# Forward transform on x as it came: row deviations in the transform matrix, x in a ring of eighths

### Which function is being tuned?

```python
# x: (4, 256, 256, 64) f32, b h w c
def _gn(v, G=32, eps=1e-5):          # v = x, so the "channels" of the groups are the 256 rows h
    B_, C_, H_, W_ = v.shape
    g = v.reshape(B_, G, C_ // G, H_, W_)          # 32 groups of 8 rows
    m = jnp.mean(g, axis=(2, 3, 4), keepdims=True)
    s = jnp.var(g, axis=(2, 3, 4), keepdims=True)
    return ((g - m) / jnp.sqrt(s + eps)).reshape(v.shape)

def layer(x_input):                  # x_input = _gn(x)
    x_in = jnp.transpose(x_input, (0, 3, 1, 2))
    x_dct = jnp.einsum('bchw,kw->bchk', x_in, MW)
    x_dct = jnp.einsum('bchw,kh->bckw', x_dct, MH)
    ...                              # attention in 8x8 blocks, convolutions: x_out
    x_out = jnp.einsum('bchw,nw->bchn', x_out, IW)
    x_out = jnp.einsum('bchw,nh->bcnw', x_out, IH)
    return jnp.transpose(x_out, (0, 2, 3, 1))

result = x + layer(_gn(x))
```

### What was edited?

ScalarE no longer normalises x. Once a batch's reciprocal deviation is known, ScalarE multiplies it into the rows of the transform matrix (dct_s, two operations a batch), and TensorE multiplies dct_s with x as it was loaded. The mean's part is a vector: four small matmuls of dct_s with the negated mean, doubled, give row_bias, which VectorE adds in the sum of left and right (scalar_tensor_tensor in place of tensor_tensor); in the difference it cancels. x_sb becomes a ring of nine parts of an eighth of a batch; a part is loaded when TensorE has read the part nine before it. VectorE's order is: sums of part n, statistics of part n + 8. y_sb is three buffers of one tile each, where it was two of two tiles; a tile is stored when its sums are done. The stage's loops over batches are written out.

```diff
+PART = 1024
+PARTS = COLS // PART
+PART_TILES = PART // BANK
+F_TILES = COLS // BANK
+F_SLOTS, Y_SLOTS, LEFT_KEPT = PARTS + 1, 3, 4
...
-        x_sb = sb("x_sb", [P, 2, 2, COLS])
-        xn = sb("xn", [P, 2, 2, 2, BANK])
-        y_sb = sb("y_sb", [P, 2, 2, 2, BATCH * BANK])
+        x_sb = sb("x_sb", [P, F_SLOTS, 2, 2, PART])
+        y_sb = sb("y_sb", [P, Y_SLOTS, 2, 2, BANK])
+        dct_s = sb("dct_s", [P, 2, 2, H])
...
             @block.sync
+                for t in range(B * F_TILES):
+                    b, col = t // F_TILES, t % F_TILES * BANK
+                    sp.wait_ge(right_used, 2 * t + 2)
+                    for m in range(2):
+                        sp.dma_start(y_rows[b, 1 + m * P:1 + (m + 1) * P, :, col:col + BANK],
+                                     y_sb[:, t % Y_SLOTS, m]).then_inc(y_stored[t % Y_SLOTS], 16)
...
             @block.gpsimd
-                        pool.wait_ge(xn_ready, b * XN_CREDIT + (q + 1) * 4 * TILES)
-                        for k in range(2):
-                            pool.dma_start(x_sb[:, k, :, q * QCOLS:(q + 1) * QCOLS],
-                                           x_view[b, :, k, :, q * QCOLS:(q + 1) * QCOLS]).then_inc(x_loaded[q], 16)
+                for n in range(B * PARTS):
+                    b, col = n // PARTS, n % PARTS * PART
+
+                    wait(pool, right_full, (n - F_SLOTS + 1) * 2 * PART_TILES)
+                    for k in range(2):
+                        pool.dma_start(x_sb[:, n % F_SLOTS, k], x_view[b, :, k, :, col:col + PART]
+                                       ).then_inc(x_loaded[n % F_SLOTS], 16)
...
             @block.vector
+                def row_stats(n):
+
+                    dve.wait_ge(x_loaded[n % F_SLOTS], n // F_SLOTS * 32 + 32)
                     for k in range(2):
                         for g in range(2):
+                            for t in range(PART_TILES):
+                                spot = g * (COLS // BANK) + n % PARTS * PART_TILES + t
+                                last = nc.vector.bn_stats(stats[:, k, spot, :],
+                                                          x_sb[:, n % F_SLOTS, k, g, t * BANK:(t + 1) * BANK])
...
+                    nc.vector.tensor_scalar(row_bias[:, b % 2, :], psum[:, 6, 8:10], 2.0, None, ALU.mult
+                                            ).then_inc(bias_ready, 1)
...
+                def add_sides(n):
...
+                    for t in range(n * PART_TILES, (n + 1) * PART_TILES):
+                        slot = t % Y_SLOTS
+                        wait(dve, y_stored[slot], t // Y_SLOTS * 32)
+                        for m in range(2):
...
+                            nc.vector.scalar_tensor_tensor(out=y_sb[:, slot, m, 0], in0=right,
+                                                           scalar=row_bias[:, b % 2, m:m + 1], in1=side,
+                                                           op0=ALU.add, op1=ALU.add)
+                            nc.vector.tensor_tensor(y_sb[:, slot, m, 1], side, right, ALU.subtract
+                                                    ).then_inc(right_used, 1)
...
+                for n in range(PARTS):
+                    row_stats(n)
+                group_stats(0)
+                for n in range(B * PARTS):
+                    add_sides(n)
+                    if n + PARTS < B * PARTS:
+                        row_stats(n + PARTS)
+                    if n % PARTS == PARTS - 1 and n + 1 < B * PARTS:
+                        group_stats(n // PARTS + 1)
...
             @block.scalar
-                                    nc.scalar.activation(
-                                        xn[:, t % 2, g, k, :], x_sb[:, k, g, bass.ds(q * QCOLS + t * BANK, BANK)],
-                                        ACT.Identity, bias=shift[:, k:k + 1], scale=rstd[:, k:k + 1]
-                                    ).then_inc(xn_ready, 1)
+                    for k in range(2):
+                        nc.scalar.activation(dct_s[:, b % 2, k, :], dct_h[:, k, :], ACT.Identity, scale=rstd[:, k:k + 1]
+                                             ).then_inc(scaled, 1)
...
             @block.tensor
+                    for m in range(2):
+                        for k in range(2):
+                            last = nc.tensor.matmul(psum[:, 6, 8 + m:9 + m], dct_s[:, b % 2, k, m * P:(m + 1) * P],
+                                                    neg_mean[:, k:k + 1], start=(k == 0), stop=(k == 1))
+                    last.then_inc(bias_full, 1)
...
                                 for k in range(2):
-                                    last = nc.tensor.matmul(psum[:, bank, :], dct_h[:, k, m * P:(m + 1) * P],
-                                                                xn[:, t % 2, g, k, :], start=(k == 0), stop=(k == 1))
+                                    last = nc.tensor.matmul(psum[:, bank, :], dct_s[:, b % 2, k, m * P:(m + 1) * P],
+                                                            x_sb[:, n % F_SLOTS, k, g, cols],
+                                                            start=(k == 0), stop=(k == 1))
```

More of the change, by code:

```diff
@@ L76, in sem @@
             return ctx.enter_context(nc.semaphore("f_" + name))
-        x_sb = sb("x_sb", [P, 2, 2, COLS])
-        xn = sb("xn", [P, 2, 2, 2, BANK])
-        left = sb("left", [P, 4, BANK])
-        y_sb = sb("y_sb", [P, 2, 2, 2, BATCH * BANK])
+        x_sb = sb("x_sb", [P, F_SLOTS, 2, 2, PART])
+        left = sb("left", [P, LEFT_KEPT, BANK])
+        y_sb = sb("y_sb", [P, Y_SLOTS, 2, 2, BANK])
         dct_h = sb("dct_h", [P, 2, H])
+        dct_s = sb("dct_s", [P, 2, 2, H])
         avg = sb("avg", [P, P])
@@ L87, in forward_phase @@
         group_mean = sb("group_mean", [P, 2])
+        neg_mean = sb("neg_mean", [P, 2])
         spread = sb("spread", [P, 2])
@@ L91, in forward_phase @@
         rstd = sb("rstd", [P, 2])
-        shift = sb("shift", [P, 2])
+        row_bias = sb("row_bias", [P, 2, 2])
         consts_loaded = sem("consts_loaded")
-        x_loaded = [sem(f"x_loaded{q}") for q in range(QUARTERS)]
+        x_loaded = [sem(f"x_loaded{i}") for i in range(F_SLOTS)]
         zeroed = sem("zeroed")
         stats_done = sem("stats_done")
+        aggregated = sem("aggregated")
         group_mm = sem("group_mm")
@@ L100, in forward_phase @@
         std_done = sem("std_done")
-        xn_ready = sem("xn_ready")
+        rstd_ready = sem("rstd_ready")
+        scaled = sem("scaled")
+        bias_full = sem("bias_full")
+        bias_ready = sem("bias_ready")
         left_full = sem("left_full")
-        left_ready = sem("left_ready")
+        left_kept = sem("left_kept")
         right_full = sem("right_full")
         right_used = sem("right_used")
-        y_stored = [sem(f"y_stored{i}") for i in range(2)]
+        y_stored = [sem(f"y_stored{i}") for i in range(Y_SLOTS)]
         pad_stored = sem("pad_stored")
@@ L109, in forward_phase, with wait @@
         y_rows = y_dram.rearrange("b h g w c -> b h g (w c)")
+        def wait(eng, sem_, value):
+            if value > 0:
+                eng.wait_ge(sem_, value)
         with nc.Block() as block:
@@ L120, in _ @@
                                      ).then_inc(pad_stored, 16)
[L121 to L130, removed]
+                for t in range(B * F_TILES):
[4 more added lines that the diff above has]
+                                     y_sb[:, t % Y_SLOTS, m]).then_inc(y_stored[t % Y_SLOTS], 16)
                 sp.wait_ge(pad_stored, 2 * B * 16)
-                for slot in range(2):
-                    sp.wait_ge(y_stored[slot], B * QUARTERS * 32 + 1)
+                for slot in range(Y_SLOTS):
+                    sp.wait_ge(y_stored[slot], len(range(slot, B * F_TILES, Y_SLOTS)) * 32)
             @block.gpsimd
             def _(pool):
-                with pool.Fori(0, B) as b:
-                    for q in range(QUARTERS):
-                        pool.wait_ge(xn_ready, b * XN_CREDIT + (q + 1) * 4 * TILES)
-                        for k in range(2):
-                            pool.dma_start(x_sb[:, k, :, q * QCOLS:(q + 1) * QCOLS],
-                                           x_view[b, :, k, :, q * QCOLS:(q + 1) * QCOLS]).then_inc(x_loaded[q], 16)
+                for n in range(B * PARTS):
[4 more added lines that the diff above has]
+                                       ).then_inc(x_loaded[n % F_SLOTS], 16)
             @block.vector
@@ L148, in _ @@
                 nc.vector.memset(eps[:], 1e-5).then_inc(zeroed, 1)
[L149 to L154, removed]
@@ L156, in row_stats @@
-                def row_stats(b, q):
-                    dve.wait_ge(x_loaded[q], b * 32 + 32)
+                def row_stats(n):
+                    dve.wait_ge(x_loaded[n % F_SLOTS], n // F_SLOTS * 32 + 32)
                     for k in range(2):
                         for g in range(2):
[L161 to L164, removed]
+                            for t in range(PART_TILES):
```

(104 more changed lines are left out.)

### What does the profiler show before the change?

The page is one execution under the profiler, slowest core; times in us unless marked ns, Lnnn a source line. Parts: engine busy times, 40 slices in busy tenths (PEclk is TensorE's granted clock), DMA queues, the critical chain, the costliest instruction groups (busy, mean ns, idle before and its releaser), DMA issues. The chain is left out here.

```text
span 4405.8 us, 160269 instructions
## 1 busy us (share of the span) xinstructions
PE 3775.9 (86%) x69392; PEld 2408.5 (55%) x69392; DVE 2700.5 (61%) x3200; ACT 2390.9 (54%) x3721; POOL 1593.0 (36%) x1125
## 2 busy tenths in 40 slices
PE   4788767888998898898889988988888898879998
PEld 1334335666666666666666666666666666533333
DVE  5665425666666566666666556666566665746666
ACT  2445434666665666566656656665666566523332
POOL 0000001555454444455445445454454454510000
PEclk9899877999998989999989989989989899889999
DMA  5575331232222323232222222222322232179999
GB/s 237 228 305 228 152 106 36 46 67 46 63 48 60 63 46 65 46 65 49 56 55 55 60 53 56 55 55 51 63 46 65 46 67 56 31 273 404 404 404 365
DMA packets 738231, 515.08 MB, mean 117 GB/s; under 512 B 610465, under 2 KB 612641, under 8 KB 727329
## 3 DMA queue, kind: packets, MB, share of 16 engines
q1 hardware_dynamic: 694048, 370.88, 30.4%
q10 hardware_dynamic: 34816, 67.12, 3.9%
q0 software_dynamic: 8704, 67.11, 3.7%
HBM read 303.19 MB, written 201.85 MB: 115 GB/s over the span
## 5 line engine op out<-in xcount | busy, mean ns | idle before, releaser
L714 DVE SCALAR_TENSOR_TENSOR psum<-m_h,m_tap_w,psum 128x1024 f32<-128x1024 f32 x1024 | 1314.6, 1284 | 29.4
L718 DVE TENSOR_SCALAR psum<-m_h,m_tap_w 128x1024 f32<-128x1024 f32 x128 | 164.2, 1283 | 997.0 <-ACT m_xc L621 994.8
L526 POOL TENSOR_TENSOR m_hi<-m_hi,m_xc 128x1024 f32<-128x1024 f32 x128 | 303.0, 2367 | 764.0 <-ACT m_hi L581 764.0
L532 POOL TENSOR_TENSOR m_sq<-m_qk 128x512 f32<-128x512 f32 x256 | 266.0, 1039 | 754.9 <-ACT m_qk L609 754.9
L1057 PE MATMUL psum<-i_z_sb,i_idct_h 128*128 128x512 f32 x1024 | 456.9, 600 | 56.2 <-DMA i_z_sb<-z_dram 56.2
L275 PE MATMUL psum<-f_xn,f_dct_h 128*128 128x512 f32 x1024 | 448.6, 601 | 12.8 <-ACT f_xn L235 12.8
L609 ACT ACTIVATE m_qk<-psum 128x512 f32<-128x512 f32 x512 | 307.7, 601 | 186.9 <-PE psum L857 186.9
L857 PEld LDWEIGHTS psum<-m_wqk,m_xd 64*128 64x128 f32 x4096 | 255.2, 191 | 221.0 <-ACT m_qk L609 142.3
L954 PEld LDWEIGHTS psum<-m_wp,m_probs 32*32 32x32 f32 x16384 | 246.5, 106 | 230.4 <-issue 229.2
L838 PE MATMUL psum<-m_dct_w,m_y_st 128*128 128x128 f32 x2560 | 318.9, 286 | 60.1 <-DMA m_y_st<-y_dram 34.4
L1057 PEld LDWEIGHTS psum<-i_z_sb,i_idct_h 128*128 128x128 f32 x1024 | 190.7, 191 | 322.3 <-issue 319.5
(11 more groups left out here) (87 smaller groups left out, 5960.6 us busy)
## 6 DMA issues: line engine op xcount, KB each, us to landing
m_y_st<-y_dram SPq DMA_DIRECT2D x256, 320.0 KB, 5.3
f_x_sb<-x POOLq DMA_DIRECT2D x32, 2048.0 KB, 15.4
y_dram<-f_y_sb SPq DMA_DIRECT2D x64, 1024.0 KB, 7.1
z_dram<-m_out SPq DMA_DIRECT2D x256, 256.0 KB, 3.8
i_z_sb<-z_dram SPq DMA_DIRECT2D x256, 256.0 KB, 11.4
i_x_sb<-x SPq DMA_DIRECT2D x128, 512.0 KB, 13.6
result<-i_o_sb ACTq DMA_DIRECT2D x128, 512.0 KB, 7.5
m_coef<-coef SPq DMA_DIRECT2D x32, 512.0 KB, 6.4
```

Of the source, the lines that this page charges most:

```text
L526: nc.gpsimd.tensor_tensor(part, part, xc[:, rows], ALU.add).then_inc(u_done, 1)
L714: nc.vector.scalar_tensor_tensor(out=conv_acc, in0=rows, scalar=tap_w[:, t:t + 1], in1=conv_acc, op0=ALU.mult, op1=ALU.add).then_inc(tap_s ...
```

### What were the times without the change?

| | |
|---|---|
| Median of three runs | 4405.76 us (4398.98 to 4413.0) |
| The profiled execution's own time | 4407.47 us |
| Its span | 4405.8 us |
| TensorE busy in the span | 3775.9 us (86%) |
| VectorE, ScalarE busy | 2700.5 us (61%), 2390.9 us (54%) |

### Faster or slower?

Run time went down by 0.78%.

The kernel took 4372.9 us (median of four runs, 4369.04 to 4378.39) against 4405.61 us before: a ratio of 0.9922, interval 0.9902 to 0.9943, that is 25 to 43 us less. The profiled execution took 4369.47 us, its span is 4367.7 us.

What follows compares the result with a forecast made beforehand. It took TensorE to bound the forward stage inside a batch, with time lost waiting for statistics between batches. Savings of 43, about 5 and 2 to 3 us made about 50 us less: 4354 us, range 4334 to 4374.

Steps and rivals of the forecast that it cites:

- The holes: Forward stage, between batches: 24 fewer statistics operations of 0.60 us in each wait, 14.3 us each, 43 us for three.
- What of the change does it: Forward stage: parts of an eighth and one spare part shorten the waits; dropping ScalarE's normalisation buys nothing inside a batch.
- Scaled matrix and bias against the first normalised tiles: Forward stage: scaled matrix and bias matmuls replace the wait for first normalised tiles, 12.8 us in all; taken as even.
- x in time: Forward stage loads: a part issued 13.7 us before batch end should arrive in time; 2 MB issues had landed in 15.4 us.
- the smaller transfers: Forward stage: late landings with three y buffers hold TensorE some 2.5 us per part, 80 us lost, about 4436 us; slower 0.02.
- The opening: First batch: statistics of an eighth, not of a quarter, remain after its last load; 8 x 0.60, about 5 us less.
- The last store: End of the forward stage: the last store is half as large, suggesting 2 to 3 us less.
- The matmuls: Forward stage: shorter holes may spare some matmuls at the lower clock; little counted for it.
- The sum: Whole kernel: the forward stage's terms together give about 50 us less, 4354 us.

### Why was the prediction right, and where its sum was off?

The kernel became faster because TensorE waits less between batches. In the forward stage, the first of three (the mix stage and the inverse stage follow), the next batch's transform can't begin before all its row statistics are done; at the end of a batch VectorE had 32 operations of them left and now has 8, and TensorE's wait for them fell from 22.3 to 8.1 us, three times. That is 42.5 us of the 45.2 us by which the forward stage became shorter.

- **The holes.** The prediction took 24 operations of 0.60 us out of each hole between a batch's last matmul and the next one's first, 43 us in all. Measured: holes of 27.55, 27.56 and 27.36 us became 13.36, 13.37 and 13.36 us, 42.4 us less. Right.
- **What of the change does it.** The prediction put it down to finer parts and one spare part, and gave the dropped normalisation nothing. With finer parts alone in the old kernel (x in eighths, y stored a tile at a time, ScalarE still normalising), the wait was 12.8 us and the forward stage 33.9 us shorter. With x read as it came but no spare part, the wait was 17.6 us, 4.49 us of it for x that could be loaded only after the batch's last matmuls. With the spare part it is 8.1 us. So the 178 us less work on ScalarE bought nothing by themselves; without the ninth buffer the new form was the slower one. Whether the old form would have done as well is open: with x in eighths its last part had landed by 172.96 us, before VectorE's last sum ended at 174.88 us, so another order of VectorE might have left 8 operations there too. That was not run.
- **Scaled matrix and bias against the first normalised tiles: even.** From the first averaging matmul to the next batch's first transform it is 198.32 to 203.56 = 5.24 us before and 182.49 to 187.72 = 5.23 us after. Right, but by luck: two effects cancel. The old stage with only its loops written out takes 198.63 to 203.28 = 4.65 us, so the scaled matrix and its bias cost 0.58 us more than the first normalised tiles, and the written-out loops gave as much back.
- **x in time.** A part of 2 MB, in two issues, landed in 9.6 us (median of an issue); the forecast needed less than about 15, and VectorE went from its last sum to the statistics without a wait. Right; the smaller transfers held nothing up.
- **The opening.** Forecast: about 5 us less, because after its last load the first batch has 8 statistics left and no longer 16. Measured: the first transform at 62.17 instead of 64.16 us, 2.0 us less. The statistics behind the last load did fall, from 9.59 to 4.84 us, 4.75 us less. Two terms that the prediction put at nothing took the rest. The last load came 1.4 us later: VectorE waits for each load of x, and its last group of statistics began at 48.67 instead of 47.28 us (at 48.36 us in the old kernel with the same eighths). VectorE's timeline before and then after:

```profile
47.28 9.59 DVE L162 BATCH_NORM_STATS2 f_stats<-f_x_sb 128x6 f32<-128x512 f32 x16 [0.32 <-DMA f_x_sb<-x]
```
```profile
48.67 4.84 DVE L161 BATCH_NORM_STATS2 f_stats<-f_x_sb 128x6 f32<-128x512 f32 x8 [0.27 <-DMA f_x_sb<-x]
```

  And 1.28 us went to a load of ScalarE's function table, which now stands behind ScalarE's wait for TensorE; with the loop it began at 1.35 us, long before. In the old kernel with its loops written out it stood behind that wait too, at 60.33 us. ScalarE's timeline after:

```profile
57.69 1.28 ACT L226 ACT_TABLE_LOAD   x1 [57.69 <-PE psum L245]
58.98 0.26 ACT L226 ACTIVATE f_std<-psum,f_eps 128x2 f32<-128x2 f32 x1
59.48 0.91 ACT L229 ACTIVATE f_dct_s<-f_dct_h,f_rstd 128x256 f32<-128x256 f32 x2 [0.23 <-DVE f_rstd L182]
```

  The Trainium skill, "ScalarE: Activation LUTs", section "What ACT_TABLE_LOAD costs", gives about 1283 ns for the load; the trace agrees with its 1.28 us. The further 1380 ns of drain that the section gives does not show behind the load: the activation began 1.29 us after the load did.
- **The last store.** Forecast 2 to 3 us less; TensorE's wait for the first y of the mix stage fell from 34.39 to 31.85 us, 2.5 us. Right.
- **The matmuls.** The four batches' matmuls took 450.3 instead of 448.6 us, 1.7 us more; shorter holes spared none at the lower clock.
- **The sum.** 42.4 + 2.0 + 2.5 - 1.7 = 45.2 us for the forward stage (the mix stage's first matmul at 584.43 instead of 629.66 us), against about 50. The step that failed most is one that the prediction took without saying it: that a stage with unchanged code takes unchanged time. The whole gained 32.7 us on one chip and 29.0 us on another, 12.5 and 16.7 us less than its forward stage. The time of 4372.9 us lies only 1.1 us inside the top of the stated range, 4334 to 4374; with the other chip's 29.0 us it would have lain just outside. That the range held is partly luck.

With the mix stage left out of both kernels, they differed by 42.8 us and their traces by 42.9: nothing is lost in the forward or the inverse stage. So what is missing is in the mix stage. In the profiled pair it took 8.1 us longer for the same 67329 matmuls, with TensorE busy 9.7 us longer and the other engines not; 661.7 us of it passed at the lower granted clock (0.5) before and 673.3 us after. The old kernel with its loops written out, which moves the mix stage's code, was no slower beyond its interval (4407.88 against 4405.98 us). When the mix stage of the new kernel was held back by 34.4 us with idle time, 27.3 us of that arrived by the medians. Over six runs, the less early the mix stage began, the less was missing (16.7 us at 45.7 us earlier, 1.7 us at none), though in four of them it lies within the interval. Chip by chip the single profiles point the same way: on the first chip the stage took 3269.5 us before and 3277.7 after; on another, 3270.2 us with the old loops written out, 3273.7 with the new kernel held back and 3274.3 without the spare part; on the one with the 29.0 us, 3268.9 us after, where an estimate from the kernel before's time (4395.55 us) gives a little under 3260. Why this stage should run longer when it begins earlier is open. Its time at the lower clock alone does not order it: the kernel held back had the most, 686.4 us.

### What carries over to other kernels?

Where a reduction over a whole batch stands before the next batch's work, count the operations of it that are left when the current batch ends; the size of the pieces, the engine's order and the buffers that are free by then set that number, and each operation was worth its full time here. Work taken off an engine that only filled in was worth nothing by itself here, and reading an input in place held its buffer until the matmul, so plan the spare buffer with it: the normalised copy had served as one. When loops are written out, look where the function-table loads went. Smaller loads can also end later in all: here the first batch's last one by 1.4 us.

### What did the runs show that was not expected?

By the medians a stage of the program whose code did not change, the mix stage, gave back a quarter or more of what the forward stage had gained (12.5 of 45.2 us, and 16.7 of 45.7 us), and less where it began less early; with it left out, nothing was given back. A sum taken from one stage's trace can therefore be right for that stage and still too high for the whole. VectorE's sum with the bias also cost a little more than the plain one: 749 against 686 ns for 128x512 float32, hidden under the matmuls.
